# Shared FFN computed in interleaved up and down tiles, a scatter gated by the up tiles, and two batches' FFN inputs written in place

### What does this kernel compute?

```python
# B, T, C = 4, 512, 512, all float32
y = _bi_wkv(x, f, f, w, u, cond)           # forward and backward scans over T
x = x + attn(y)                            # RWKV time mix, then channel mix:
#   channel mix: x + sigmoid(xr2 @ Wr) * (square(relu(xk2 @ Wk)) @ Wv)
z = _bi_wkv(x, f, f, w2, u2, cond)         # sigmoid(x) * a second scan of f ("xs" below)
logits = z @ gate_w.T                      # 32 experts, best 8 of 2 groups of 4
x_lat = z @ fc1_w.T                        # 512 -> 256, into the routed experts
routed = (sum over 8 experts of weight * relu2(x_lat @ w1[e].T) @ w2[e].T) @ fc2_w.T
shared = relu2(z @ shared_up_w.T) @ shared_down_w.T      # 512 -> 1024 -> 512
out = x + shared + routed
```

### What does the change do?

- Shared FFN on PE: instead of eight up tiles and then four down tiles for each batch, the loop takes one up tile and then one step of all four down products (four matmuls), on the hidden tile of two before (`down(n - 2)`), through all 32 up tiles. The four down sums of a batch stay in four PSUM banks, and two banks serve the up tiles, where three did.
- Scatter: each four indirect DMAs wait for an up tile, `5 + 3 * g // 4` of group g. The wait for the scatter's completion after every second token tile is gone; one is left at its end.
- `W1`'s last quarter is loaded in four pieces as the steps of the last batch's down products end. The other quarters wait for the same counts of up tiles as before.
- DVE adds no down tile between the steps of the routing weights; all come after them.
- `xs` of batch 2 is, like that of batch 3, made and kept in `XS`, without DRAM. The sigmoid is written there too.
- Twelve `fg_tiles` come ahead of the last channel mix and four behind it, with six PSUM banks in place of three. ACT squares the last batch's centred values before the sigmoids of batch 2.

```diff
@@ -155,9 +155,13 @@
             return 8 * (b + 1) + ORDER.index((1, m)) + 1
+        def direct(b):
+            return isinstance(b, int) and b >= B - 2
         def xs_out(b, m):
-            return XS[:, b, m] if isinstance(b, int) and b == B - 1 else side(b, m)
+            return XS[:, b, m] if direct(b) else side(b, m)
@@ -220,7 +224,7 @@
...
         w_loaded = {n: sem("loaded_" + n) for n in SQUARES}
-        xs_in = [sem(f"xs_in{b}") for b in range(B)]
+        xs_in = [sem(f"xs_in{b}") for b in range(B - 2)]
@@ -340,7 +344,7 @@
             for q in range(2):
-                eng.wait_ge(S[f'xs_stored{q}'], stored(B - 2))
+                eng.wait_ge(S[f'xs_stored{q}'], stored(B - 3))
@@ -354,10 +358,6 @@
...
                 sp.dma_start(XS[:, b], view(xs_dram, b)).then_inc(xs_in[b], 16)
-            if 0 not in bs:
-                sp.wait_ge(S['r2_mm'], 4 * B)
-                ld(sp, UPW, 'upT').then_inc(S['up_loaded'], 16)
@@ -380,9 +380,13 @@
...
             load_w1(2)
+            for k in range(0, KS, 2):
+                if k + 2 < KS:
+                    sp.wait_ge(S['down_step'], (KS - 1) * (B - 1) + k + 2)
+                else:
+                    sp.wait_ge(S['down_mm'], K * B)
+                sp.dma_start(W1[:, E - KS + k:E - KS + k + 2], w1[:, E - KS + k:E - KS + k + 2]).then_inc(S['w1_loaded'], 16)
             sp.wait_ge(S['scattered'], 16 * NT * TOPK)
-            sp.wait_ge(S['down_mm'], K * B)
-            load_w1(3)
@@ -429,10 +433,12 @@
...
                 for j in range(TOPK):
+                    g = (n * TOPK + j) // 4
+                    if j % 4 == 0:
+                        pool.wait_ge(S['up_mm'], 5 + 3 * g // 4)
...
                                             XLR[:, n], None).then_inc(S['scattered'], 16)
-                if n % 2:
-                    pool.wait_ge(S['scattered'], 16 * TOPK * (n + 1))
+            pool.wait_ge(S['scattered'], 16 * TOPK * NT)
@@ -446,7 +452,9 @@
                         .then_inc(y_added[g % RING], 16)
-        FG_BANK = [n % 3 if n < 8 else 5 + n % 3 for n in range(NT)]
+        DOWN_BANK = (2, 3, 4, 7)
+        EARLY = NT - TT
+        FG_BANK = [(3, 4, 0, 1, 7, 2)[n % 6] if n < EARLY else (5, 6, 7, 2)[n - EARLY] for n in range(NT)]
@@ -455,12 +463,12 @@
...
                 if tt == 0:
-                    pe.wait_ge(*((xs_in[b], 16) if b < B - 1 else (S['xs_ready'], 4 * B)))
-                if n == 8:
+                    pe.wait_ge(*((xs_in[b], 16) if b < B - 2 else (S['xs_ready'], 4 * b + 4)))
+                if n == EARLY:
                     pe.wait_ge(S['v2_evac'], 4 * B)
-                if 3 <= n < 8 or n >= 11:
-                    pe.wait_ge(S['rows_copied'], n - 2)
-                    pe.wait_ge(S['logits_copied'], n - 2)
+                if 6 <= n < EARLY:
+                    pe.wait_ge(S['rows_copied'], n - 5)
+                    pe.wait_ge(S['logits_copied'], n - 5)
@@ -482,30 +490,34 @@
                 return ins
-            def shared(b, between=lambda: None, after=KS - 1):
-                if b == 0:
+            def up(n):
+                b, m = divmod(n, KS)
+                if n == 0:
                     pe.wait_ge(S['up_loaded'], 16)
-                if b < B - 1:
+                if m == 0 and b < B - 2:
                     pe.wait_ge(xs_in[b], 16)
-                for m in range(KS):
-                    n = KS * b + m
-                    if n >= 3:
-                        pe.wait_ge(S['up_relu'], n - 2)
-                    product(bank(n % 3), UPW, [XS[:, b, k] for k in range(K)], m, K).then_inc(S['up_mm'], 1)
-                    if m == after:
-                        between()
-                pe.wait_ge(S['up_ready'], KS // 2 * (b + 1))
-                if b == 0:
+                if n >= 2:
+                    pe.wait_ge(S['up_relu'], n - 1)
+                product(bank(n % 2), UPW, [XS[:, b, k] for k in range(K)], m, K).then_inc(S['up_mm'], 1)
+            def down(n):
+                b, k = divmod(n, KS)
+                pe.wait_ge(S['up_ready'], n // 2 + 1)
+                if n == 0:
...
                 for m in range(K):
-                    n = K * b + m
-                    if n >= 2:
-                        pe.wait_ge(S['down_evac'], n - 1)
-                    product(bank(3 + n % 2), DOWNW, [HS[:, k] for k in range(KS)], m, KS).then_inc(S['down_mm'], 1)
-            fg_tiles(pe, range(8, NT))
+                    if k == 0 and b:
+                        pe.wait_ge(S['down_evac'], K * (b - 1) + m + 1)
+                    ins = pe.matmul(bank(DOWN_BANK[m]), DOWNW[:, k, m * P:(m + 1) * P], HS[:, k],
+                                    start=(k == 0), stop=(k == KS - 1))
+                    if k == KS - 1:
+                        ins.then_inc(S['down_mm'], 1)
+                if k < KS - 1:
+                    ins.then_inc(S['down_step'], 1)
+            fg_tiles(pe, range(EARLY, NT))
@@ -514,11 +526,15 @@
                   .then_inc(S['ranked'], 1)
-            shared(0, ranks, 5)
-            shared(1)
-            shared(2)
-            shared(3)
+            for n in range(KS * B + 2):
+                if n < KS * B:
+                    up(n)
+                if n == 2:
+                    pe.wait_ge(S['rows_copied'], NT)
+                if n >= 2:
+                    down(n - 2)
+                if n == 3:
+                    ranks()
@@ -636,9 +652,11 @@
...
                     act.wait_ge(S['up_mm'], n + 1)
-                    if m == 0 and b:
+                    if b and m < KS - 1:
+                        act.wait_ge(S['down_step'], (KS - 1) * (b - 1) + m + 1)
+                    elif b:
                         act.wait_ge(S['down_mm'], K * b)
-                    act.activation(HS[:, m], bank(n % 3), ACT.Relu).then_inc(S['up_relu'], 1)
+                    act.activation(HS[:, m], bank(n % 2), ACT.Relu).then_inc(S['up_relu'], 1)
@@ -789,19 +807,14 @@
                 dve.tensor_reduce(XLR[:, of, AT_W:AT_W + TOPK], EQ3[:, of], AX.X, ALU.add).then_inc(S['weighed'], 1)
-            weigh(0)
-            weigh(1)
-            down_tile(dve, 0, 0)
-            weigh(2)
-            down_tile(dve, 0, 1)
-            weigh(3)
-            down_tile(dve, 0, 2)
+            for g in range(B):
+                weigh(g)
...
             did(dve.tensor_tensor(EBL, ends, ICOL.rearrange("p (i o) -> p i o", o=1).to_broadcast([P, NB, E]), ALU.is_le))
-            down_tile(dve, 0, 3)
...
             dve.tensor_scalar(EBU, EBF, float(E - 1), None, ALU.min).then_inc(S['routed'], 1)
+            down(dve, 0)
@@ -878,7 +891,7 @@
...
             dve.wait_ge(S['down_mm'], n + 1)
-            dve.tensor_tensor(XN[:, b, m], XN[:, b, m], bank(3 + n % 2), ALU.add).then_inc(S['down_evac'], 1)
+            dve.tensor_tensor(XN[:, b, m], XN[:, b, m], bank(DOWN_BANK[m]), ALU.add).then_inc(S['down_evac'], 1)
@@ -958,7 +971,7 @@
...
                     part2_early_sp(sp, range(B - 2))
-                if prev:
+                if prev and nxt:
@@ -975,7 +988,8 @@
...
             iteration(B - 1, True, False, last_items, None)
-            part2_early_sp(sp, range(B - 2, B - 1))
+            sp.wait_ge(S['r2_mm'], 4 * B)
+            ld(sp, UPW, 'upT').then_inc(S['up_loaded'], 16)
@@ -1091,7 +1105,7 @@
...
                 if which == 2 and isinstance(b, int):
-                    act.wait_ge(S['xs_ready'], 4 * b)
+                    act.wait_ge(S['xs_ready'], 4 * min(b, B - 2))
@@ -1139,9 +1153,9 @@
...
                     act.wait_ge(S['xnew_ready'], 4 * b + m + 1)
-                    if m >= 2:
+                    if m >= 2 and not direct(b):
                         act.wait_ge(S['xs_ready'], 4 * b + m - 1)
-                    act.activation((TMP, RS)[m % 2], XN[:, bass.ds(b, 1), m].rearrange("p o t -> p (o t)"), ACT.Sigmoid).then_inc(S['xnew_sig'], 1)
+                    act.activation(xs_out(b, m) if direct(b) else (TMP, RS)[m % 2], XN[:, bass.ds(b, 1), m].rearrange("p o t -> p (o t)"), ACT.Sigmoid).then_inc(S['xnew_sig'], 1)
@@ -1188,6 +1202,8 @@
...
                     own(1, b + 1)
+                else:
+                    square(2, b)
@@ -1223,13 +1239,10 @@
...
             iteration(B - 1, False)
-            logits(act, range(0, 2))
-            square(2, B - 1)
-            logits(act, range(2, 4))
             rsqrt(2, B - 1)
-            logits(act, range(4, 6))
+            logits(act, range(0, 6))
             own(2, B - 1)
-            logits(act, range(6, 8))
+            logits(act, range(6, EARLY))
@@ -1439,7 +1452,7 @@
                 dve.wait_ge(S['fin_done'], side_made(b, m))
-                dve.scalar_tensor_tensor(xs_out(b, m), (TMP, RS)[m % 2], out_scale[:, bass.ds(b, 1)], side(b, m),
+                dve.scalar_tensor_tensor(xs_out(b, m), xs_out(b, m) if direct(b) else (TMP, RS)[m % 2], out_scale[:, bass.ds(b, 1)], side(b, m),
@@ -1490,10 +1503,7 @@
...
                 x_new_all(b - 1)
-                x_sides(b - 1, (0, 1))
```

(32 more changed lines are left out.)

### Where does the old version spend its time?

One profiled execution on the slowest core, in us unless ns is written; L12 is line 12 of the kernel. 1 busy time (PEld: TensorE's weight loads), 2 busy tenths in 40 slices (PEclk: granted clock), 3 DMA queues, 4 the chain that ended last, 5 costly groups with the idle time before them and its releaser, 6 DMA issues.

```text
span 1357.9 us, 14142 instructions
## 1 busy us (share of the span) xinstructions
PE 1113.0 (82%) x3686; PEld 651.8 (48%) x3687; DVE 735.3 (54%) x1387; ACT 461.2 (34%) x694; POOL 596.1 (44%) x461
## 2 busy tenths in 40 slices
PE   0374599979987999799999840997999999999928
PEld 0131244334433443445444310443888888888813
DVE  8574478998989999524870000001544444444425
ACT  3352356546544644231201010020333333333300
POOL 3222213642453256200076676300577777777720
PEclk9887799999988999799999965998999999999959
DMA  3969900003000203103039332134677777777685
GB/s 125 316 195 358 333 13 35 24 16 108 15 23 8 78 24 126 51 12 124 1 113 377 113 108 93 61 101 136 115 127 126 124 126 128 130 127 126 90 215 184
DMA packets 126786, 159.67 MB, mean 118 GB/s; under 512 B 8736, under 2 KB 103968, under 8 KB 126752
## 3 DMA queue, kind: packets, MB, share of 16 engines
q1 hardware_dynamic: 97568, 119.93, 28.5%
q0 software_dynamic: 29184, 39.34, 15.7%
HBM read 80.72 MB, written 78.51 MB: 117 GB/s over the span
## 4 chain that ended last, share of the span: by engine, by line
PE 56%; DVE 19%; issue 6%; another core or an unknown queue 6%; DMA 5%; SPq 3%; ACT 3%; POOL 1%; DVEq 0%; POOLq 0%; ACTq 0%
PE banks L482 17%; PE banks L545 10%; PE banks L566 10%; PE banks L1547 8%; DMA arena<-fT 4%; DVE arena L1323 3%; DVE arena L1420 3%; PE banks L535 3%; PE banks L556 3%; PE banks L1565 2%; DVE arena L1304 2%; PE banks L1572 1%; PE banks L465 1%; DVE arena L1331 1%
## 5 line engine op out<-in xcount | busy, mean ns | idle before, releaser
L1547 PE MATMUL banks<-arena 128*128 128x512 f32 x896 | 390.7, 597 | 29.2 <-ACT arena L1078 18.6
L445 POOL DMA_INDIRECT sums<-arena x160 | 249.5, 1559 | 186.3 <-ACT arena L670 153.4
L482 PE MATMUL banks<-arena 128*128 128x512 f32 x576 | 258.9, 610 | 66.5 <-ACT arena L644 45.6
L1547 PEld LDWEIGHTS banks<-arena 128*128 128x128 f32 x896 | 171.2, 192 | 246.8 <-issue 225.6
L482 PEld LDWEIGHTS banks<-arena 128*128 128x128 f32 x576 | 112.0, 196 | 210.5 <-issue 140.5
L432 POOL DMA_INDIRECT slots_in<-arena x128 | 130.2, 1017 | 103.0 <-DVE arena L790 47.6
L545 PE MATMUL banks<-arena 128*128 x640 | 152.4, 381 | 0.0
L566 PE MATMUL banks<-arena 128*128 x640 | 151.2, 379 | 0.0
L881 DVE TENSOR_TENSOR arena<-arena,banks 128x512 f32<-128x512 f32 x16 | 11.0, 686 | 223.3 <-PE banks L482 107.2
L1565 PE MATMUL banks<-arena 128*128 128x512 f32 (+1 forms) x64 | 45.6, 879 | 96.4 <-DVE arena L1386 72.4
L545 PEld LDWEIGHTS banks<-arena 128*128 128x128 f32 x640 | 116.1, 191 | 13.1 <-issue 0.4
(11 more groups left out here) (177 smaller groups left out, 1284.0 us busy)
## 6 DMA issues: line engine op xcount, KB each, us to landing
slots_in<-arena SPq DMA_DIRECT2D x8, 2800.0 KB, 18.2
arena<-slots_in SPq DMA_DIRECT2D x80, 280.0 KB, 3.2
sums<-arena SPq DMA_DIRECT2D x4, 2176.0 KB, 20.4
arena<-fT SPq DMA_DIRECT2D x32, 256.0 KB, 2.6
arena<-xT SPq DMA_DIRECT2D x8, 1024.0 KB, 5.4
arena<-w2T SPq DMA_DIRECT2D x4, 2048.0 KB
arena<-w1T SPq DMA_DIRECT2D x4, 2048.0 KB
arena<-sums SPq DMA_DIRECT2D x16, 512.0 KB, 8.8
```

The source lines that it names most:

```text
L445: pool.indirect_dma_start(sums[g % RING], bass.IndirectOffsetOnAxis(ap=DESTU[:, g:g + 1], axis=0), YO[:, i % 4, c], None, compute_op=ALU.add)\
L482: ins = pe.matmul(out, w[:, k, m * P:(m + 1) * P], x[k], start=(k == 0), stop=(k == kt - 1))
L1547: ins = pe.matmul(out, w[:, k, m * P:(m + 1) * P], x[:, k], start=(k == 0), stop=(k == kt - 1))
```

### How fast was the old version?

| | before |
|---|---|
| Median of 3 runs | 1360.53 us (1357.4 to 1361.72) |
| The profiled execution's own time | 1360.03 us |
| Its span in the trace | 1357.9 us |
| PE busy | 1113.0 us (82%) |
| DVE busy | 735.3 us (54%) |
| POOL busy | 596.1 us (44%) |
| ACT busy | 461.2 us (34%) |
| Mean granted clock of PE over the span | 0.927 |

### What did the forecast say?

The prediction took PE's shared FFN and what feeds it as the bound, then the loads the expert stage waits for. Experts 70 us earlier, with 10 us of delay returning, gave 1360.5 - 70 + 10 = 1300 us; range 1278 to 1345 us.

### Did it help?

The kernel now needs 3.1% less time.

The changed kernel takes 1317.68 us (median of 10 runs, 1313.19 to 1321.22) where the kernel before, run beside it, takes 1359.79 us (10 runs, 1343.88 to 1363.18). The ratio is 0.9694, 95% interval 0.9664 to 0.9725: 42 us faster.

What follows compares the result with a forecast made beforehand.

Steps and rivals of the forecast that it cites:

- What it loses is mostly one stretch, in which ACT starts its relus late, while the scatter runs: Shared FFN: between about 762 and 847 us ACT starts relus after idle stretches of 6 to 16 us; PE waits.
- a held ACT: Shared FFN: something unnamed holds ACT before its relus; after the change this can no longer cost as much.
- PE reaches the up tiles near 639 us: Ahead of the shared FFN: four logit tiles leave the place behind the channel mix, so PE arrives 2 to 3 us earlier.
- The FFN's own work is 221 us: Shared FFN on PE: 512 records at 0.431 us each; without any hold PE ends at about 861 us.
- Experts 13 us after PE's end (861 to 874): Expert start: W1 waits for PE's last tiles, slots arrive in 8.69 us; experts start near 874, 70 us earlier.
- Interleaving gives each relu 6.9 us where it had 3.4: Shared FFN: each relu has 6.9 us of PE work beside it, so a held ACT costs less; no separate gain given.
- The gated scatter falls back when PE falls back: Scatter beside the shared FFN: its gate slows it with PE, so a held ACT costs less; no separate gain given.
- 10 us of the delay come back: Shared FFN: the gate's pace is nearly that of before, so some of ACT's delay returns, 10 us in the likeliest case.
- The strongest way to slower: ACT held 13 to 16 us at some 18 relus under the scatter: 140 us lost, near 1385 us; chance of slower 0.08.

### Why was the prediction right, and where its sizes were off?

The main cause of the gain is the scatter's new gate: of the 42 us, 29 are shown to be its. While POOL issues indirect DMAs with too little rest, the semaphore updates of PE reach ACT and DVE late, so that PE, its work done by the profile, waits for relus that could have run. Such a stretch is called a hold here, and an up tile late when its relu starts over 1 us behind its end. The breaks in PE's matmuls inside the shared FFN fell from 65.2 to 20.9 us, which is all of the 43.4 us by which the span shrank, to within 1 us. Taken out of the changed kernel, with everything else of the change left in and the old wait after every 16 DMAs back, the gate left a ratio to the kernel before of 0.9996 (0.9980 to 1.0012); with it in, 0.9758 (0.9702 to 0.9814) beside runs of the kernel before of the same time. And a pause after every 8 DMAs, the only edit to the old kernel, gave 0.9777 (0.9761 to 0.9793) and no late tile.

How the gate does it is in part argued. It doesn't shorten the runs: the kernel before rests after every 16 DMAs, the changed one first issues 35 in a row. It makes the rests longer. When PE's count is late, POOL stops too, for 2.5, 3.7, 4.0 and 3.4 us, and four of the seven late relus start in these stops, two more 1.4 us behind them. The kernel before rested for 1.8 us at a time from 753.5 to 842.7 us, and eight up tiles in a row were late. It isn't a rule: seven of those eight relus started while POOL issued, and with the gate taken out a rest of 3.3 us at 843.5 us didn't end the hold.

The 29 us are the 1343.8 us without the gate against 1314.6 with it, two sets of runs in which the kernel before took 1345 us. The other 13 us are open. The kernel before took 1359.8 us beside the changed one (one of its ten runs 1343.9) and 1345 us in the later comparisons, the changed one 1317.7 and 1314.6. That the hold of the kernel before was shorter at 1345 us is only likely, as no trace was kept of it; by the traces that there are, in which the FFN without the gate is still 19.8 us shorter than before, the interleaving could have part of them.

Point by point:

- "What it loses is mostly one stretch, in which ACT starts its relus late, while the scatter runs": right. That no releaser could be named was right too, but "a held ACT" was the wrong culprit. ACT started 0.02 to 0.03 us after each update that came; the updates themselves were late, from PE to ACT, DVE and POOL alike (in the changed kernel DVE began its four adds of one batch together at 785.27 us, 5.7 us behind the last of their down products). The semaphore records of the trace before show it, and weren't read.
- PE reaches the up tiles near 639 us: 640.1 measured. The last xs held the four tiles as forecast, but behind that wait they took 10.80 us at a granted clock of 0.74, where half of the old group's 15.76 us at 1.00 was forecast; so the move was worth 1.1 us, not 2 to 3.
- The FFN's own work is 221 us: shown by the kernel that had the interleaving and a pause after 8 DMAs, where it took 221.6 us.
- Experts 13 us after PE's end (861 to 874): 11.1 us measured. But when pauses take the hold away, the scatter ends last and not PE: in the kernel of the last point PE was through at 860.1, the scatter's last DMA went out at 885.8, and the experts started at 891.3. The prediction has no term for pauses that cost the scatter time.
- Interleaving gives each relu 6.9 us where it had 3.4, offered as one of two reasons: of no measurable worth while updates are held for up to 46 us, by the times of the kernel with the gate taken out (1343.8 us beside 1345.0). Where nothing is held, it shortens the FFN from 229.8 to 221.6 us, by waits of 1.8 us between batches that disappear.
- "The gated scatter falls back when PE falls back": right in kind. In the changed kernel POOL itself stops for the late count; the longest lateness is 23.1 us, where it was 41.2.
- "10 us of the delay come back": this is the term that was mis-sized. The FFN took 249.3 us, so 28 us over its 221 (20.9 us of breaks, and the rest mostly the lower clock that followed: 0.91 granted over 640 to 760 us), and that explains why the time is 1317.7 and not 1300. It was an allowance, made from how near the gate's pace (four DMAs for 0.75 of 6.9 us) is to the old one. With that pace the changed kernel still issues 35 DMAs in a row from 695.87 us, and loses 11.8 us at its end, then 24 in a row from 751.16.
- The strongest way to slower, a hold at each of some 18 relus, didn't come about: 7 of 32 tiles were late. Its sum doesn't come out either: with 140 us in place of the 10, the prediction's own terms give 1360.5 - 70 + 140 = 1430 us, not 1385.

Of the forecast gain of 60 us, 18 are the hold that remains, 28 us where 10 were allowed. That this lands within the stated range is helped by luck: the range was set from a kernel before of 1360 us, and beside one of 1345 us the same change gained 31 us, about half of the 60. And the gate worked on the hold although the prediction named the wrong thing as held.

Not settled is what in the chip holds the updates. The runs exclude the bytes: with 0.94 MB moved in place of 10.62 in the same stretch, the breaks were 64.2 us (65.2). They tie the hold to POOL's indirect DMAs and the rests between them; whether the issuing, the packets or the completions do it wasn't separated.

### What carries over to other kernels?

When a profile shows waits that "remote" or "an unknown queue" ended, though the engine that should have ended them is long done, compare the recorded semaphore updates with its ends before blaming the engine that waits, and look what POOL is doing. Break long trains of indirect DMAs with short waits for their completion, here 1.8 us after every 8, before restructuring what runs beside them: that one line was worth 30 us, as much as the whole change beside the same baseline. With interleaving as well it was worth 38 us, and then the scatter was what the experts waited for. A gate on another engine's progress is a weaker tool: added alone to the kernel before, where the up tiles come in batches of eight, it let a run of 53 pass, stopped POOL for 26 us, and made the kernel slower (1.0072).

### What did the runs show of the hardware?

- PE's semaphore updates were up to 46.1 us late while POOL issued indirect DMAs (one each 1.27 us); in the changed kernel four came within 0.28 us once POOL had stopped. ACT's updates reached PE at once, in 0.05 us, in the same stretch.
- How many DMAs and how much rest: runs of 8 with rests of 1.8 us had no late tile of 32, in two kernels. Runs of 16 with the same rests had 8 and 9 late. The kernel with the gate alone, with runs of 53 and 44, had 4 late, one by 29.8 us.
- When it starts: in both long runs of the changed kernel, from 695.87 and from 751.16 us, the up tile that ended some 15 DMAs in was on time, and the next, 20 in, was 21.5 and 9.1 us late. With the gate taken out, the third run of 16, behind a rest of 4.9 us, had no late tile to its end at 753.3 us; after 1.75 us of rest, the tile that ended at 760.47, five DMAs into the fourth, was the first late one. So 1.8 us of rest was enough after 8 DMAs and not after 16.
- PE's granted clock followed its waits: over 760 to 850 us it was 0.65 in the kernel before, where PE waited most of the time, 0.96 after, and 1.00 with the pause after 8.
- With the scatter last, the slots arrived in 8.75 us where the last quarter of W1 was issued right before them, behind the wait for the scatter, and in 2.87 us where its pieces had gone out before that wait. The changed kernel has the pieces, but its last down product ends after the scatter, so they go out just ahead of the slots all the same (8.26 us). Whether the cutting or the earlier place in the order makes the difference wasn't tried.
